# Graph attention with a residual norm on one core: first conversions on ScalarE, one comparison fewer on VectorE in every other head, the last three groups summed by parts

**Trace summary.** One profiled execution on the slowest core, in us unless ns is written; L12 is line 12 of the kernel. 1 busy time (PEld: TensorE's weight loads), 2 busy tenths in 40 slices (PEclk: granted clock), 3 DMA queues, 4 the chain that ended last, 5 costly groups with the idle time before them and its releaser, 6 DMA issues.

```text
span 2074.1 us, 74808 instructions
## 1 busy us (share of the span) xinstructions
PE 1981.7 (96%) x33296; PEld 1949.6 (94%) x33296; DVE 1985.7 (96%) x2209; ACT 1933.0 (93%) x1959; POOL 179.6 (9%) x179
## 2 busy tenths in 40 slices
PE   7677999999999999999999999999999999999997
PEld 5567999999999999999999999999999999999997
DVE  3998999999999999999999999999999999999887
ACT  4477999999999999999999999999999999999995
POOL 0210000000020001000010001000010001001000
PEclk9889999999999999999999999999999999999998
DMA  8999999978777867788777877778777877734311
GB/s 296 331 369 376 295 286 258 268 219 266 225 264 233 293 221 259 234 257 270 254 239 249 268 250 235 253 236 292 238 249 237 281 244 245 231 90 127 87 49 42
DMA packets 289935, 498.59 MB, mean 240 GB/s; under 512 B 133008, under 2 KB 142224, under 8 KB 289616
## 3 DMA queue, kind: packets, MB, share of 16 engines
q1 hardware_dynamic: 285408, 477.96, 71.2%
q0 software_dynamic: 4080, 15.73, 2.1%
q10 hardware_dynamic: 128, 0.13, 0.0%
HBM read 438.83 MB, written 25.56 MB: 224 GB/s over the span
## 4 chain that ended last, share of the span: by engine, by line
ACT 46%; PE 22%; DVE 19%; issue 9%; DMA 3%; SPq 0%; DVEq 0%; POOL 0%; ACTq 0%; POOLq 0%
ACT big L539 44%; PE acc L1028 21%; DVE big L746 7%; DVE big L752 5%; DMA raw<-in_adj_dram 3%; ACT big L581 1%; DVE big L733 1%; ACT big L587 1%; DVE nat L673 1%; DVE big L726 1%; DVE big L724 1%; DVE nat L666 1%; DVE big L785 1%; PE acc L958 1%; DVE nat L660 0%
## 5 line engine op out<-in xcount | busy, mean ns | idle before, releaser
L1028 PE MATMUL acc<-big 128*128 128x130 f16 x32768 | 1881.9, 220 | 41.2 <-DVE big L752 21.0
L1028 PEld LDWEIGHTS acc<-big 128*128 128x128 fp8e4 x32768 | 1869.8, 98 | 53.5 <-issue 52.5
L539 ACT ACTIVATE big<-big,d_all 128x1024 int8<-128x1024 f32 x1732 | 1825.3, 1148 | 26.4 <-PE acc L1028 25.8
L746 DVE SCALAR_TENSOR_TENSOR big<-big,AT 128x1024 uint32<-128x1024 uint32 x512 | 621.3, 1214 | 33.9 <-ACT big L539 32.3
L752 DVE SCALAR_TENSOR_TENSOR big<-AT,big 128x1024 uint32<-128x1024 uint32 x512 | 621.9, 1215 | 1.7
L733 DVE TENSOR_SCALAR big<-big,d_all 128x1024 uint8<-128x1024 f32 x316 | 231.1, 743 | 0.0
L660 DVE TENSOR_SCALAR nat<-raw 128x2048 uint8<-128x2048 int32 x128 | 158.8, 1240 | 5.9 <-DMA raw<-in_adj_dram 5.5
L666 DVE TENSOR_SCALAR nat<-raw 128x2048 uint8<-128x2048 int32 x128 | 158.7, 1240 | 0.0
L483 POOL TENSOR_TENSOR wden<-big,ab 128x16 f32<-128x16 f32 x31 | 61.1, 1971 | 867.7 <-DVE big L775 867.7
L673 DVE SCALAR_TENSOR_TENSOR nat<-nat 128x512 uint32<-128x512 uint32 x128 | 87.3, 682 | 0.0
L988 PE MATMUL acc<-big 128*128 128x256 f32 x256 | 65.2, 419 | 1.1 <-DVE AT L719 1.1
(11 more groups left out here) (64 smaller groups left out, 348.7 us busy)
## 6 DMA issues: line engine op xcount, KB each, us to landing
raw<-in_adj_dram SPq DMA_DIRECT2D x256, 1024.0 KB, 8.2
big<-v_parts SPq DMA_DIRECT2D x512, 260.0 KB, 8.7
v_parts<-big SPq DMA_DIRECT2D x16, 1040.0 KB, 7.2
big<-s_rows SPq DMA_DIRECT2D x32, 512.0 KB, 9.7
AT<-in_x_dram SPq DMA_DIRECT2D x16, 512.0 KB, 8.8
big<-in_x_dram POOLq DMA_DIRECT2D x8, 1024.0 KB, 12.2
out_dram<-big POOLq DMA_DIRECT2D x7, 1024.0 KB, 7.6
AT<-nat SPq DMA_TRANSPOSE x112, 3.2
```

Source lines behind the costliest of these rows:

```text
L539: return nc.scalar.activation(sgn[:, g % NB, :, b, :], sq[:, h % 2], ACT.Sign, bias=dflat[:, r:r + 1], scale=-1.0)
L746: nc.vector.scalar_tensor_tensor(out=word(sgn, g % NB), in0=word(sgn, g % NB), scalar=EDGE[g % 2], in1=edges(c, g), op0=ALU.bitwise_and, o ...
L1028: return nc.tensor.matmul(acc[:, k, o:o + 2 * VO], m[:, g % NB, t // 2, b, t % 2 * P:(t % 2 + 1) * P], Vr[:, v:v + 2 * VO], start=opens, s ...
```

**Old kernel.**

| what | value |
| --- | --- |
| time, median of 3 runs | 2075.06 us (2074.85 to 2075.51) |
| the profiled execution: time, span | 2075.84 us, 2074.1 us |
| busy share of the span: TensorE, VectorE, ScalarE, GpSimd | 96%, 96%, 93%, 9% |
| mean granted TensorE clock | 0.988 |
| HBM read and written | 438.83 MB, 25.56 MB |
| chain that ended last: ScalarE, TensorE, VectorE, issue, DMA | 46%, 22%, 19%, 9%, 3% |

**Task.**

```python
# x: (8192, 256) f32, adj: (8192, 8192) int32 (0 or 1), W: (4, 256, 64), a: (4, 128)
xt  = einsum('ni,hio->hno', x, W)
src = einsum('hnf,hf->hn', xt, a[:, :64])
dst = einsum('hnf,hf->hn', xt, a[:, 64:])
e   = leaky_relu(src[:, :, None] + dst[:, None, :], 0.2)
e   = where(adj > 0, e, -inf)
h   = einsum('hij,hjf->hif', softmax(e, axis=2), xt)
out = layernorm(x + h.transpose(1, 0, 2).reshape(8192, 256))   # no scale, eps 1e-5
```

**Patch.**

- In the setup, the first-column conversion of units 1 to 7 moves from VectorE (`is_gt`, then an addition) to ScalarE (`Sign(0.5 - x)`, whose bit 4 is the edge). The load that reuses a raw buffer now waits for both halves.
- In chunks 1 to 6, VectorE makes 9 compares in heads 0 and 2 and 10 in heads 1 and 3; before it made 10 in every head. ScalarE makes the other sign: 55 or 54 in place of 54.
- The last three groups of the last pass are summed row part by row part over all three groups, in place of group by group; only the very last group was in that order before.
- The two loads of residual rows (1 MB each) for chunks 0 and 1 wait for group 16 of the work, in place of group 14.

```diff
@@ -70,6 +70,7 @@
         mv = sb("mv", [P, T, 2], fp32)
         rstd = sb("rstd", [P, T], fp32)
         half = sb("half", [P, T], fp32)
+        point5 = sb("point5", [P, 1], fp32)
         shift = sb("shift", [P, T], fp32)
         big = sb("big", [P, 25760], fp32)
@@ -301,10 +302,10 @@
-        def scalar_blocks(g, first=False, last=False):
+        def scalar_blocks(g, h, first=False, last=False):
             if first:
                 return B - 1 if g % 4 == 3 else B
-            return B - g % 2 - (g in (7, 11)) if not last else B if g == 0 else B - 1
+            return B - g % 2 - (g in (7, 11)[:1 + h % 2]) if not last else B if g == 0 else B - 1
@@ -346,6 +347,7 @@
             def load(c, U):
                 if c or U > 1:
                     sp.wait_ge(conv_done, c * UN + U - 1)
+                    sp.wait_ge(first_done, c * UN + U - 1)
                 for z in range(2):
                     k = U % 2 * 2 + z
                     rows = adj_v[c, U // 2, U % 2, z] if c else adj_first[U // 2, U % 2, z]
@@ -438,6 +440,7 @@
             nc.gpsimd.affine_select(out=ident[:, :], in_=ident[:, :], compare_op=ALU.not_equal, fill=1.0,
                                     base=0, pattern=[[-1, P]], channel_multiplier=1).then_inc(ident_set, 1)
             nc.gpsimd.memset(half[:, :], -0.5).then_inc(ident_set, 1)
+            nc.gpsimd.memset(point5[:, :], 0.5).then_inc(ident_set, 1)
             pool.wait_ge(mx_done, 1)
             nc.gpsimd.partition_all_reduce(M[:, :], mx[:, :], P, RMAX).then_inc(M_done, 1)
@@ -472,7 +475,7 @@
                 pool.wait_ge(*staged(g))
             pool.wait_ge(ab_done, 1)
-            pool.wait_ge(neg_done, 14 + 4)
+            pool.wait_ge(neg_done, NG + 2 + 4)
             load_res(0, 0)
             load_res(1, 1)
@@ -544,6 +547,15 @@
                 nc.scalar.activation(edges(0, U)[:, U % 2 * CW:(U % 2 + 1) * CW].bitcast(fp32).rearrange("p (q b i) -> p b q i", q=2, b=B),
                                      tp[:, U % 2].rearrange("p (b q i) -> p b q i", q=2, b=B), ACT.Copy).then_inc(kept, 1)
+            def first_columns(U):
+                act.wait_ge(ident_set, 4)
+                act.wait_ge(raw_in[U % 2 * 2], 16 * (U // 2) + 16)
+                act.wait_ge(raw_in[U % 2 * 2 + 1], 16 * (U // 2) + 16)
+                if U > 1:
+                    act.wait_ge(tp_done, U - 1)
+                nc.scalar.activation(bits(0, U % 2).bitcast(i8), columns(U, 0), ACT.Sign,
+                                     bias=point5[:, 0:1], scale=-1.0).then_inc(first_done, 1)
+
             for g in range(NG):
                 n = g % 2
                 act.wait_ge(U_done, 2 * g + 2)
@@ -562,9 +574,11 @@
                     act.wait_ge(nd_done, 1)
                     act.wait_ge(proj_done, 4)
                     act.wait_ge(row_in[0], 16)
-                    for b in range(scalar_blocks(z, True)):
+                    for b in range(scalar_blocks(z, 0, True)):
                         ins = sign(z, 0, b)
                     ins.then_inc(sgn_done, 1)
+                for U in first_columns_with(g):
+                    first_columns(U)
                 for U in turned_after(g):
                     keep(U)
@@ -599,7 +613,7 @@
                             for U in kept_in_first(g):
                                 keep(U)
                         act.wait_ge(sums_done, p * NG + g + 1)
-                        blocks = scalar_blocks(g, first, last)
+                        blocks = scalar_blocks(g, h, first, last)
                         for b in range(blocks):
                             ins = sign(g, h, b)
                             if b == blocks - 1:
@@ -663,6 +677,8 @@
                 W = c * UN + U
                 if W:
                     dve.wait_ge(merge_done, W)
+                dve.wait_ge(raw_in[U % 2 * 2], 16 * (W // 2) + 16)
+                dve.wait_ge(raw_in[U % 2 * 2 + 1], 16 * (W // 2) + 16)
                 nc.vector.tensor_scalar(bits(c, 2), columns(U, 1), 0.0, BELOW[1], ALU.is_gt, ALU.add).then_inc(conv_done, 1)
             def merge(c, U):
@@ -763,8 +779,6 @@
                     lows(g - 1)
                 for U in merged_with(g):
                     merge(0, U)
-                for U in first_columns_with(g):
-                    first_columns(0, U)
                 for U in last_columns_with(g):
                     last_columns(0, U)
             lows(NG - 1)
@@ -845,7 +859,7 @@
                             masks_of(n, g, c, (0 if first else compared_ahead(c)) + compared(g, h, first, not more))
                         if ended and g == 1:
                             high(p, 0)
-                        by_scalar = scalar_blocks((g + 1) % NG, first, not more)
+                        by_scalar = scalar_blocks((g + 1) % NG, h, first, not more)
                         if by_scalar < B:
                             compares(n + 1, g + 1, h, by_scalar)
                         busy = g == 1 if ended else True
@@ -1053,12 +1067,33 @@
                                 ins = add(b, cd, t)
                 ins.then_inc(sums_done, 1)
+            def sums_by_parts(p, groups):
+                for part in range(3):
+                    for g in groups:
+                        if part == 0:
+                            pe.wait_ge(pos_done, p * NG + g + 1)
+                            pe.wait_ge(neg_done, p * NG + g + 5)
+                            pe.wait_ge(v_in[g], 16 * p + 16)
+                            pe.sem_inc(pe_passed, 1)
+                        for t in range(T)[ROWS_OF_PART[part]]:
+                            for b in range(B):
+                                for cd in range(2):
+                                    k, o = slot(p, t, cd)
+                                    v = g * SV + b * HV + cd * 2 * VO
+                                    ins = nc.tensor.matmul(acc[:, k, o:o + 2 * VO],
+                                                           (pos, neg)[cd][:, g % NB, t // 2, b, t % 2 * P:(t % 2 + 1) * P],
+                                                           Vr[:, v:v + 2 * VO], start=False, stop=False, skip_group_check=True)
+                    if part < 2:
+                        ins.then_inc(part_done, 1)
+                ins.then_inc(sums_done, len(groups))
+
             for p in range(NP):
-                for g in range(NG):
+                for g in range(NG - 3 if p == NP - 1 else NG):
                     if p == 0:
                         for U in turned_in_first(g):
                             turn_first(U)
                     sums(p, g)
+            sums_by_parts(NP - 1, range(NG - 3, NG))
 # ---- launch: one core; inputs and outputs as the reference has them ----
```

**Effect.** New time over old: 0.9932, so faster.

The kernel with the change took 2061.94 us (median of 6 runs, 2060.93 to 2062.88), the kernel before 2075.81 us in the runs beside it (2074.85 to 2077.69). The ratio is 0.9932, with a 95% interval from 0.992 to 0.9945: 13.9 us less. The profiled execution has a span of 2059.1 us, 15.0 us less than the 2074.1 us of before.

The account below looks back on a forecast made before the run. The prediction took VectorE as full in the setup, with the DMA close behind, fuller than ScalarE in the like chunks, and late at the end. Gains of 5, 2 and 4.3 us made 11.3 us, so 2063.8 us, between 2058 and 2069.5.

Parts of the forecast that it names:

- The direction: Whole kernel: chances of 0.91 for faster, 0.06 for within 0.2% and 0.03 for slower.
- a cap on the setup by the DMA: Setup: with the DMA at 0.92, only 8% of the stretch can go before transfers set the pace.
- a relief by residual rows loaded later: First pass, at the DMA's limit: deferring 2 MB of residual rows relieves it by 5.5 us at 380 GB/s.
- setup and first pass: Setup and first pass: seven conversions leave full VectorE, 8.7 us in all, of which 5 us were counted.
- six like chunks: Like chunks: twelve compares leave VectorE, signs go to ScalarE; 0.3 us for each of six pairs of heads, 2 us.
- end: Kernel's end: part 0 complete 120 matmuls before TensorE's end in place of 40, so VectorE starts sooner; 4.3 us.
- The way to the slower side: Setup and like chunks: ScalarE becomes the limit, adding up to 12 x 1.15 us; about 2084 us, chance of slower 0.03.
- estimated 2.2 us: Setup: each conversion on ScalarE takes about twice a Sign of 1024 columns, 2.2 us, fitting its idle time.

**Why the prediction was right, and which terms were off.**

**What made the kernel faster.** About half of the gain is the setup: VectorE was its only full engine (79.99 of 80 us), and taking one conversion of 1.24 us per unit from it brought the units from 12.26 us apart to 11.0 us. With the conversions moved alone the kernel took 2068.53 us in place of 2075.36 us, 6.8 us less. With the sums by parts alone it took 2070.75 us (4.6 us less), with one compare fewer on VectorE in every other head alone 2072.01 us (3.35 us less). Together that is 14.8 us; the whole change measured 13.9 us, which agrees within the intervals of these ratios (about 0.1% each, 2 us). The prediction said 2063.8 us, 11.3 us less; the measured 2061.94 us lie in its range. The direction held, each of the three places gained, and each by the engine that the prediction had named as full or late there. Two of its reasons did not hold, a cap on the setup by the DMA and a relief by residual rows loaded later, and one of its terms was miscounted. All three terms were on the small side.

| place | predicted | trace of the whole change | edit alone, timed |
| --- | --- | --- | --- |
| setup and first pass | 5 us | 7.5 us | 6.8 us |
| six like chunks | 2 us | 3.0 us | 3.35 us |
| end | 4.3 us | 4.5 us | 4.6 us |

**The setup term was too small, by the step that capped it.** Seven conversions of 1.24 us leave VectorE there, 8.7 us in all. The prediction counted 5 us, because the DMA's busy share was 0.92 and only 8% of the stretch could be taken out before the transfers set the pace. That share isn't how much of the possible rate is used. In the stretch from 50 to 130 us the rate rose from 330 to 363 GB/s as the share went from 0.92 to 0.98. From 93 to 136.5 us of the changed kernel it was 397 GB/s at a share that the profile gives as 1.04, above the 380 GB/s that went with a share of 1.00 from 130 to 210 us of the kernel before. The Trainium skill, DMA: Bandwidth & Descriptors, section "Where 436 GB/s comes from", keeps apart some 358 GB/s of HBM per core and a fabric ceiling of 435 GB/s; its section on measured bandwidth gives 425 GB/s for a core whose neighbour is idle. This trace, of a kernel on one core, goes with the latter, since 397 GB/s is above 358.

What did end the gain was TensorE. Six of the seven conversions gave their whole 1.24 us: the raw load at 119.65 us of the kernel before is at 112.21 us in the changed one, 7.4 us earlier. The seventh gave nothing, as VectorE then sat idle for 1.2 us until TensorE's projection of x was done; the next load has the same lead (131.97 and 124.55 us). TensorE's 32 projection matmuls took 9.53 us there (113.29 to 122.82 us, mean granted clock 0.74, between its two levels), and 7.07 us at a granted clock of 1.00, the upper level, one unit earlier (101.88 to 108.95 us). The kernel before has such slow matmuls too (32 in 9.60 us from 108.39 us on), but there VectorE had other work until they were done and did not wait. With three more conversions on ScalarE, 3.7 us were taken from VectorE and the span fell by only 2.0 us: one of the three was lost in the same way, in a wait of 1.18 us for the projection. ScalarE's waits for raw rows grew from 3.1 to 5.6 us in that run, but VectorE waited for none up to 93 us.

**The first pass gave nothing back, but not for the reason given.** The prediction had the deferred residual rows relieve the first pass by 5.5 us. They couldn't: in the kernel before, these loads were issued at 206.66 us, when the last wait of VectorE for raw rows in that pass (until 163.54 us) was long over. With the conversions alone, and the residual rows not deferred, the lead of 6.7 us at the first load of that pass was still 6.8 us at the end of the second pass. The whole change leads by 0.7 us more than that, but already at the raw load at 146.73 us (147.43 us with the conversions alone), before either kernel loads residual rows. So the deferral isn't its cause; it wasn't run by itself.

**In the like chunks the term was counted for half of the pairs.** The prediction weighed VectorE's and ScalarE's load over two heads, about 118 us, and gave 0.3 us to each of six pairs, 2 us. Six chunks of four heads are twelve pairs, with one compare moved in each; its own rate makes 3.6 us. With that edit alone the like chunks fell by 3.6 us in the trace and the time by 3.35 us. So the count was off and the rate came out right, but in part by luck, for the average over a pair hid where the time is. The limit changes from head to head. In head 2, VectorE was full and ScalarE had 2 us of room, so the head went from 59.33 to 58.66 us, the whole compare. In head 0, ScalarE was full already (59.52 of 59.52 us), since four normalisations fall in it, so nothing came of it, and head 1 behind it became 0.17 us longer. Only head 0 of the first like chunk, which has no such normalisations, also gained 0.67 us. Single passes with the same edit differ by up to 1.0 us from one trace to another (59.11 us with the whole change and 58.15 us with the compares alone for one head 3), which is why the six chunks sum to 3.0 us in one and 3.6 us in another.

**The end was right to 0.3 us.** VectorE's three finishing parts, 4.1 us apart, set the end, not TensorE. Part 0 is complete 80 matmuls sooner when the last three groups are summed part by part. With the parts alone its finishing started 4.4 us earlier (2052.91 against 2057.30 us) while TensorE ended at 2059.25 us against 2058.96 us, and the span fell by 4.3 us.

**The way to the slower side didn't come.** The prediction's rival had ScalarE become the limit, by waiting for raw rows in the setup and by the 12 added signs. ScalarE's waits for raw rows in the setup were 2.6 us in all from 46 to 93 us, and VectorE had no idle time in that stretch (47.00 of 47 us), so they cost nothing. Where ScalarE was full, an added sign cost 0.17 us, in the head behind it.

**What to carry to other kernels.**

Where one engine is full and its neighbour half idle, an operation moved is worth its whole duration for as long as the next limit isn't reached; here that was six of seven. Look at a DMA limit as a rate that must rise, not as a busy share that is already high, and look also at the engine that the full one will wait for next, here TensorE at a low granted clock. Balance two engines pass by pass, not on the mean: the fuller one can change with work that only some passes have. And when a tail runs in parts behind a matmul engine, let that engine finish the first part early over several groups; here TensorE ended only 0.3 us later, and the parts overlap with its last matmuls.

**What was unexpected of the hardware.**

A conversion of 128x2048 int32 to every fourth byte (int8) took 2.59 us on ScalarE, against 1.15 us for a Sign of 128x1024 f32 with contiguous int8 out: more than twice that (2.30 us), where the prediction estimated 2.2 us. It cost no time here, as ScalarE had the room. The Copy with a constant scale over the same shapes took 2.48 us. On VectorE the same conversion took 1.24 us. The Trainium skill, ScalarE: Activation LUTs, section "What ACT_TABLE_LOAD costs", gives 280 ns and 0.833 ns per element for an activation whose bias is an operand, for fp32 and bf16. As an estimate that makes 1.13 us for 1024 elements, and the trace agrees for the Sign (1.148 us); for 2048 it makes 1.99 us, and there the trace of the conversion differs (2.59 us). Which of the int32 input and the strided output costs the 0.6 us wasn't tried.
